# A one-core language-model tower: routed sum with one halving, weight loads moved, instruction orders and PSUM banks rearranged

**Profile.** How to read it: one execution, slowest core, us unless ns; L and a number is a source line. 1 busy time by engine, 2 the same in 40 slices (tenths; PEclk the granted TensorE clock), 3 DMA queues, 4 the chain that set the end, 5 groups by cost and what they waited for, 6 DMA issues and landing times.

```text
span 913.3 us, 20623 instructions
## 1 busy us (share of the span) xinstructions
PE 836.2 (92%) x4676; PEld 622.4 (68%) x4676; DVE 715.4 (78%) x2033; ACT 665.0 (73%) x1952; POOL 519.4 (57%) x629
## 2 busy tenths in 40 slices
PE   4368999999999999999999999999999999999994
PEld 3245767677776767677676767677676777677572
DVE  3354997978888897988888897988888897988564
ACT  2565787877878687787878687787868687787533
POOL 3440475565566575565566575565566476565556
PEclk9556999999999999999999999999999999999996
DMA  6647113031312112031312212031312202031000
GB/s 204 187 102 152 33 31 79 10 79 34 77 37 63 51 26 73 16 79 34 77 37 56 58 24 72 19 80 34 77 37 50 64 22 72 20 80 35 13 12 23
DMA packets 30861, 53.17 MB, mean 58 GB/s; under 512 B 8792, under 2 KB 16984, under 8 KB 30324
## 3 DMA queue, kind: packets, MB, share of 16 engines
q1 hardware_dynamic: 29748, 51.58, 22.1%
q0 software_dynamic: 1088, 1.31, 1.0%
HBM read 11.70 MB, written 8.39 MB: 22 GB/s over the span
## 4 chain that ended last, share of the span: by engine, by line
PE 59%; DVE 22%; issue 9%; POOL 3%; ACT 3%; DMA 2%; DVEq 1%; SPq 0%; POOLq 0%; ACTq 0%
PE ps_vec L1411 14%; PE ps_vec L1377 10%; PE ps_s L1307 6%; PE ps_o L1354 4%; DVE shared_a L1057 3%; PE ps_acc L1447 3%; PE ps_t L1326 3%; DVE shared_a L1022 3%; DVE shared_a L1035 3%; DVE arrows L1004 3%; PE ps_vec L1447 3%; PE ps_o L1447 2%; DVE shared_a L1032 2%; PE ps_turn L1447 2%; PE ps_t L1335 2%
## 5 line engine op out<-in xcount | busy, mean ns | idle before, releaser
L530 POOL TENSOR_TENSOR shared_a<-shared_a 128x512 f32<-128x512 f32 x128 | 172.7, 1349 | 25.6 <-ACT shared_a L731 19.4
L964 DVE CUSTOM_DVE_ANT_0 ps_s<-ps_s,mask 128x128 f32<-128x128 f32 x256 | 76.4, 298 | 87.3 <-PE ps_s L1307 83.0
L682 ACT ACTIVATE work<-ps_t 128x512 f32<-128x512 f32 x192 | 115.2, 600 | 25.3 <-PE ps_t L1335 19.1
L1307 PE MATMUL ps_s<-k_stack,q_stack 96*128 96x256 f32 x512 | 113.4, 305 | 18.0 <-DMA q_stack<-q_l 12.1
L530 POOL TENSOR_TENSOR shared_a<-shared_a,scaled_own 128x512 f32<-128x512 f32 x96 | 123.9, 1290 | 8.7 <-ACT scaled_own L731 1.3
L1307 PEld LDWEIGHTS ps_s<-k_stack,q_stack 96*128 96x128 f32 x512 | 91.3, 198 | 42.9 <-DMA q_stack<-q_l 14.5
L967 DVE CUSTOM_DVE_ANT_0 ps_s<-ps_s,mask 128x256 f32<-128x256 f32 x256 | 118.7, 464 | 0.0
L659 ACT ACTIVATE ps_s<-ps_s,row_min 128x256 f32<-128x256 f32 x256 | 116.4, 455 | 0.0
L1057 DVE SCALAR_TENSOR_TENSOR shared_a<-ps_acc,v_sum,shared_a 128x512 f32<-128x512 f32 x128 | 95.6, 747 | 18.9 <-PE ps_acc L1447 15.3
L657 ACT ACTIVATE ps_s<-ps_s,row_min 128x128 f32<-128x128 f32 x256 | 89.6, 350 | 22.6 <-DVE row_min L967 21.8
L1411 PE MATMUL ps_vec<-at_h,xt_h 128*128 128x512 f32 x256 | 103.7, 405 | 2.5 <-issue 1.5
(11 more groups left out here) (180 smaller groups left out, 2397.5 us busy)
## 6 DMA issues: line engine op xcount, KB each, us to landing
q_stack<-q_h SPq DMA_DIRECT2D x128, 128.0 KB, 2.3
q_stack<-q_l SPq DMA_DIRECT2D x64, 128.0 KB, 2.4
out<-shared_a SPq DMA_DIRECT2D x32, 256.0 KB, 2.0
k_stack<-k_h SPq DMA_DIRECT2D x128, 32.0 KB, 1.8
shared_a<-b_t SPq DMA_DIRECT2D x8, 512.0 KB, 6.1
shared_a<-a_t SPq DMA_DIRECT2D x2, 1024.0 KB, 7.6
k_stack<-k_l SPq DMA_DIRECT2D x64, 32.0 KB, 1.8
work<-w_q SPq DMA_DIRECT2D x4, 256.0 KB, 3.6
```

The costliest lines, as they stand in the source:

```text
L530: nc.gpsimd.tensor_tensor(result[:, t, :], last, scaled(t, r), ALU.add).then_inc(added, 1)
L682: nc.scalar.activation(dst.rearrange("p g q -> p (g q)"), ps_t[:, :], ACT.Exp, scale=-1.0).then_inc(prob_ready, 1)
L1307: mm = nc.tensor.matmul(ps_s[:, h % 2, t * S:(t + 1) * S], q_stack[0:STACK, c, g, t, :], k_stack[0:STACK, c, :], start=True, stop=True)
```

**Timings so far.**

- median of 3 runs: 914.57 us
- the profiled execution: 915.09 us, span 913.3 us
- PE busy: 836.2 us (92%)
- DVE busy: 715.4 us (78%)
- ACT busy: 665.0 us (73%)
- POOL busy: 519.4 us (57%)
- PE busy and granted clock, 25 to 50 us: 10.53 us, 0.57
- PE busy and granted clock, 50 to 75 us: 17.78 us, 0.50
- PE busy and granted clock, 75 to 100 us: 20.26 us, 0.78
- from 100 us to 812 us: clock 1.00 throughout

**Task.**

```python
h = (emb[x] @ W + b) * sqrt(512)                         # EMB 75 -> 512
# attention: 16 heads of 32, 4 key/value heads, window 256, alibi, causal
n = layernorm(h)
w = softmax(q @ k.T / sqrt(32) + alibi + mask)
h = h + (w @ v) @ Wo
# routed layer: 64 arrows of rank 16, the best 4 are taken
n = layernorm(h)
vecs = einsum('arh,bsh->bsar', A, n)                     # 64 x 16 = 1024 values per token
arrows = norm(vecs, axis=-1)
routes = one_hot(top_k(arrows, 4)).sum / 4
v = einsum('bsa,bsar->bsr', routes, vecs)                # sum over the 64 arrows
delta = einsum('bsa,ajr,bsr->bsj', routes, B, v)
h = h + n @ W.T + bias + delta
```

**Change tried.**

`sum_arrows` adds the two halves of the 1024 routed values once (to 512) instead of twice (to 256), and the reduction behind it runs over 512 values. SyncE issues block 0's stacks before load 2, and loads 3 and 4 in iteration 0 behind the first shift's stack; the residual weights' stacks move to load 2, load 7 behind block 1's second stack. On every engine the iteration's order is new, and so are the banks of several small products: `x_turn` of a block's first tile and the last two `out_chunk` pairs move from the head of an iteration to the end of the one before, and so do scores 5 and 6. The diff, cut (the rest of the orders on ScalarE, VectorE and TensorE is rearranged in the same way):

```diff
@@ -324,6 +324,9 @@
             sp.dma_start(bias_rows[:, :], bias.rearrange("(o n) -> o n", o=1).broadcast_to([P, D])).then_inc(bias_in, 16)
 
             def load_piece(i):
+                if i == 2:
+
+                    stack_residual()
                 if i == 1:
 
                     sp.wait_ge(set_pe, 1)
...
@@ -360,8 +363,9 @@
             stack_high(m_a, m_b, m_stacked)
             sp.wait_ge(set_dve, 6)
             stack_low(m_a, m_b, m_low, m_stacked)
-            stack_high(we_a, we_b, we_stacked)
-            stack_low(we_a, we_b, we_low, we_stacked)
+            def stack_residual():
+                stack_high(we_a, we_b, we_stacked)
+                stack_low(we_a, we_b, we_low, we_stacked)
 
             def stack_first(b, c):
 
...
@@ -403,6 +407,12 @@
                 f, n = b - 1, b + 1
                 attn, ffn, more = live(b), live(f), live(n)
                 fresh = more and not first(n)
+                if attn:
+                    stack_shift(b, 0)
+                if isinstance(b, int) and b == 0:
+                    load_piece(3)
+                if isinstance(b, int) and b == 0:
+                    load_piece(4)
                 if isinstance(b, int) and b == 0:
                     load_piece(5)
                 if attn:
...
@@ -411,29 +421,23 @@
                     stack_first(n, 0)
                 if isinstance(b, int) and b == 0:
                     load_piece(6)
+                if ffn:
+                    store(f, 0)
                 if more:
                     stack_last(n, 0)
+                    stack_first(n, 1)
+                    stack_last(n, 1)
                 if isinstance(b, int) and b == 0:
                     load_piece(7)
                 if more:
-                    stack_first(n, 1)
-                    stack_last(n, 1)
                     stack_first(n, 2)
+                    stack_last(n, 2)
+                    stack_first(n, 3)
+                    stack_last(n, 3)
                 if isinstance(n, int) and n == 0:
                     load_piece(2)
-                if isinstance(n, int) and n == 0:
-                    load_piece(3)
-                if more:
-                    stack_last(n, 2)
-                if ffn:
-                    store(f, 0)
+                if ffn:
                     store(f, 1)
-                if more:
-                    stack_first(n, 3)
-                    stack_shift(n, 0)
-                    stack_last(n, 3)
-                if isinstance(n, int) and n == 0:
-                    load_piece(4)
 
             iteration(-1)
             iteration(0)
...
@@ -543,53 +547,56 @@
                 f, n = b - 1, b + 1
                 attn, ffn, more = live(b), live(f), live(n)
                 fresh = more and not first(n)
-                if isinstance(b, int) and b == 0:
-                    split(0)
-                if isinstance(b, int) and b == 0:
-                    split(1)
                 if fresh:
                     double(n)
-                if attn:
-                    make_shift(b, 0)
                 if ffn:
                     add_scaled(f, 0, 0)
-                    add_scaled(f, 0, 2)
                 if isinstance(b, int) and b == 0:
                     split(2)
+                if ffn:
+                    add_scaled(f, 0, 2)
                 if fresh:
                     rstd_attn(n)
                 if ffn:
                     add_scaled(f, 0, 4)
                     add_scaled(f, 0, 6)
                     add_scaled(f, 0, 8)
-                    add_scaled(f, 0, 10)
                 if isinstance(b, int) and b == 0:
                     split(3)
+                if ffn:
+                    add_scaled(f, 0, 10)
                 if attn:
                     make_shift(b, 1)
                 if ffn:
                     add_scaled(f, 0, 12)
+                if isinstance(n, int) and n == 0:
+                    split(0)
+                if ffn:
                     add_scaled(f, 0, 14)
                     join(f, 0)
                     add_scaled(f, 1, 0)
+                if isinstance(n, int) and n == 0:
+                    split(1)
+                if ffn:
                     add_scaled(f, 1, 2)
                     add_scaled(f, 1, 4)
                     add_scaled(f, 1, 6)
                     add_scaled(f, 1, 8)
+                    add_scaled(f, 1, 10)
                 if attn:
                     rstd_ffn(b, 0)
+                if fresh:
+                    keep(n)
                 if live(n + 1):
                     gather(n + 1)
-                if ffn:
-                    add_scaled(f, 1, 10)
                 if attn:
                     rstd_ffn(b, 1)
                 if ffn:
                     add_scaled(f, 1, 12)
                     add_scaled(f, 1, 14)
                     join(f, 1)
-                if fresh:
-                    keep(n)
+                if more:
+                    make_shift(n, 0)
 
             pool.wait_ge(idx_in, 16)
             pool.wait_ge(const_pool, 10)
...
@@ -671,7 +678,7 @@
 
                 after(act, shifted, b, n_shift, 32 * p)
                 act.wait_ge(turned_shift, b * 2 + p + 1)
-                nc.scalar.copy(shift_h[:, :], (ps_turn[:, :], ps_turn[:, :])[p][0:16, 0:P]).then_inc(shifth_ready, 1)
+                nc.scalar.copy(shift_h[:, :], (ps_o[:, :], ps_turn[:, :])[p][0:16, 0:P]).then_inc(shifth_ready, 1)
 
             def prob_out(b, c, j):
                 if j == 0:
...
@@ -743,147 +750,147 @@
-                if ffn:
-                    square(f, 0, 0)
+                if isinstance(f, int) and f == 0:
+                    split(7)
                 if attn:
                     exps(b, 7)
                 if ffn:
-                    square(f, 0, 1)
                     x_hi(f, 1)
                 if attn:
                     log_sums(b, 0)
                     exps(b, 8)
+                if ffn:
+                    square(f, 0, 0)
+                if attn:
                     exps(b, 9)
-                if ffn:
-                    route_out(f, 0)
-                if attn:
-                    shift_hi(b, 0)
-                if ffn:
-                    scale_out(f, 0, 0, ps_vec[:, 1, :])
-                    scale_out(f, 0, 2, ps_o[:, :])
                 if isinstance(b, int) and b == 0:
                     split(2)
+                if ffn:
+                    square(f, 0, 1)
+                if attn:
...
@@ -929,7 +936,7 @@
             def variance(b):
                 after_apart(dve, y_done, b, 1, 1)
                 for t in range(TT):
-                    nc.vector.tensor_tensor_reduce(out=ps_o[:, :][:, t * EA:(t + 1) * EA], in0=ps_o[:, :][:, t * EA:(t + 1) * EA],
+                    nc.vector.tensor_tensor_reduce(out=ps_turn[:, :][:, t * EA:(t + 1) * EA], in0=ps_turn[:, :][:, t * EA:(t + 1) * EA],
                                                    in1=e_tok[:, t, 0:EA], scale=1.0, scalar=0.0, op0=ALU.mult, op1=ALU.add,
                                                    accum_out=var[:, t:t + 1]).then_inc(var_ready, 1)
 
...
@@ -1031,11 +1038,8 @@
                 dve.wait_ge(routed_ready, f * TT + t + 1)
                 nc.vector.tensor_tensor(routed[:, 0:AR // 2], routed[:, 0:AR // 2], routed[:, AR // 2:AR],
                                         ALU.add).then_inc(halved, 1)
-                after_apart(dve, halved, f, 2 * TT, 2 * t + 1)
-                nc.vector.tensor_tensor(routed[:, 0:AR // 4], routed[:, 0:AR // 4], routed[:, AR // 4:AR // 2],
-                                        ALU.add).then_inc(halved, 1)
-                after_apart(dve, halved, f, 2 * TT, 2 * t + 2)
-                nc.vector.tensor_reduce(out=v_sum[:, t, :], in_=routed[:, 0:AR // 4].rearrange("p (a r) -> p r a", r=R),
+                after_apart(dve, halved, f, TT, t + 1)
+                nc.vector.tensor_reduce(out=v_sum[:, t, :], in_=routed[:, 0:AR // 2].rearrange("p (a r) -> p r a", r=R),
                                         axis=AX.X, op=ALU.add).then_inc(vsum_ready, 1)
 
             def combine(f, t, r, ps):
...
@@ -1073,126 +1077,127 @@
-                if attn:
-                    minimum(b, 5)
-                if ffn:
-                    x_lo(f, 0)
-                    stats(f, 1)
-                if attn:
-                    minimum(b, 6)
-                    minimum(b, 7)
                 if ffn:
                     norm_x(f, 1)
+                if attn:
+                    minimum(b, 8)
                 if isinstance(f, int) and f == 0:
                     split(7)
                 if attn:
-                    minimum(b, 8)
-                if ffn:
+                    minimum(b, 9)
+                if ffn:
+                    x_lo(f, 1)
                     norms(f, 0, 0)
                 if attn:
-                    minimum(b, 9)
+                    minimum(b, 10)
                 if ffn:
                     norms(f, 0, 1)
+                if attn:
```

(166 more changed lines are left out.)

290 lines of the change are left out of this document (147 added, 143 removed).

**Estimate beforehand.** The prediction took TensorE as the limit in the steady blocks. From 914.6 us it subtracted 6 us for the steady blocks and 10 us for the start, giving 898.6, so 899 us, range 886 to 912.

**Outcome.** Faster: a run takes 3.7% less time than it did.

The changed kernel takes a median of 879.84 us (4 runs, 878.9 to 884.89) beside 914.62 us for the kernel before: ratio 0.9627, 95% interval 0.9592 to 0.9662, 34.8 us faster. The forecast was 899 us. The profiled execution is the longest of the four, 884.89 us, with a span of 883.1.

The account below looks back on a forecast made before the run.

Parts of the forecast that it names:

- that the time falls: Whole kernel: predicted faster with chance 0.80, the same 0.07, slower 0.13.
- the waits for combines: Steady blocks: VectorE's combine ends most of PE's visible waits before the row products into ps_vec, 17.0 us over the run.
- the bound of the steady gain: Steady blocks: PE visibly idle at most some 1.6 us per block, so a new order recovers 20 us at most.
- the start: Kernel start: GpSimd's splits (4.52, 4.48 us) and stack waits (6.91, 6.72 us), 22.6 us, of which 10 us come back.
- the sum: VectorE's routing sum: dropping the 831 ns second halving, with the 593 ns reduction doubling, gains about 0.24 us twice per block.

**Why the prediction was wrong.**

**The main cause.** The kernel became faster because the new order of the steady block, with the banks that go with it, shortened each steady block from 51.57 to 49.11 us. From the first block's transposes to the sixteenth's the profiled executions differ by 34.0 us, and the medians of the whole kernels by 34.8. With the second halving put back into the changed kernel, so that the orders and the loads alone differ from the kernel before, it took 881.77 us beside 915.01. With the loads put back instead, all but the place of one small stack, it took 882.27 us. So neither the shorter sum nor the moved loads make the gain; putting both back at once was not run, nor was the new order of one engine alone or the new banks alone.

**What in the order.** In the kernel before, TensorE waited for row products behind VectorE's in-order queue: the sums over the arrows, with 1.06 us of visible wait per block for one combine behind the second tile's sum. Taking time out of that queue paid: the single halving alone gave 17.0 us, that one combine moved ahead of the sum 9.8 us. Filling TensorE's wait paid little: three products that wait for nothing, put ahead of the first tile's late row products, gave 3.5 us (912.04 beside 915.55), and half a query product moved into the visible wait gave nothing (915.83), since that work had been filling the next wait. Nor do the gains add up: the halving with both of these moves took 903.8 us, 5.8 us more than the halving alone, and the halving with the early combine and another such move took 910.57 us. In the changed kernel TensorE no longer waits visibly for a combine between 200 and 780 us, and in a steady block the sums are off the chain of waits. That the places of the products against the sums make the gain is argued from this; no run isolates it.

**A second thing the order changed** is when VectorE and GpSimd meet. With both halvings and the new order VectorE's busy time per block is 41.58 us, against 43.45 before, for the same instructions. Two of them explain 1.78 us of that: the second halving of the second tile took 1.27 us before and 0.42 after, the scaling of the next block's embeddings (L939 before, L946 after) 1.40 and 0.47; both had met an add of GpSimd. Both stood in the queue ahead of something that TensorE waited for. How the 2.3 us per block split between these collisions and the new distance of the products from the sums was not separated by a run; that stays open.

**Right:** that the time falls, and that the waits for combines are something a new order can remove.

**Wrong, the bound of the steady gain.** This is the step that failed most. It was that PE's visible idle time, some 1.6 us per block and 20 us in all, is the most that an order can recover; 6 us was then booked for it, where the blocks gave 34.0. The block lost 2.46 us: 1.16 us of visible idle and 1.30 us of busy time for the same 292 products. In the timeline before, products whose duration reads 0.39 to 0.50 us start 0.23 us apart, and where one starts 0.58 us after the last, as row product 4 of the first tile does (420.52 and 421.10 us), no idle time shows. The Trainium skill says the same in Perfetto Trace Analysis, section "Tensor Engine Instruction (MATMUL, LD_WEIGHTS)": the profiler estimates the end of a product rather than observing it. This trace agrees: products that read 0.39 us start 0.22 us apart. Adding up the distances of starts instead of the busy time would have shown more room. An estimate from TensorE's timeline of both blocks, in which each shape of product gets the lower quartile of its own distances as its rate: the products need 46.2 of 51.57 us before and 46.5 of 49.11 after, so the lateness falls from 5.4 to 2.6 us per block.

**Wrong, the start.** The step was that 10 of 22.6 us come back when block 0's stacks go ahead of the loads; the 22.6 us were GpSimd's two splits and the waits for a stack of block 0 and one of block 1. With the loads put back the kernel took 2.4 us more by the medians, inside the noise. The 6.7 us of block 1's stack could not come back: it is issued behind load 6 in both kernels and took 7.13 us after the change. GpSimd's splits did leave the chain, but ScalarE takes its copies of pieces 2 and 3 in a fixed place of its order, before exponentials that block 0's scores need. It now waits 4.1 and 9.4 us there for loads that start later; in the profiled execution, the longest of the four, the piece of w_t took 10.19 us to land, and block 0's first transposes for the routed layer began at 99.5 us in place of 94.4. In the trace with the second halving put back, whose loads are the same, ScalarE waited 4.5 us for that piece and the transposes began at 93.2 us. So what the start is worth stays open within these few us.

**Mis-sized, the sum.** The mean of 831 ns for the second halving was taken as the price of each, which gave 0.24 us twice per block. The two differ, 0.43 and 1.27 us, and the long one was on the chain together with a semaphore's gap: in the old order the single halving took 1.1 us off each block and 17.0 us off the kernel. In the new order, where the second halving takes 0.43 and 0.42 us, the same edit takes 0.03 us per block off VectorE's busy time and 1.9 us off the kernel by the medians, inside the noise.

**What to carry to other kernels.**

When a saturated engine waits on another's in-order queue, take work out of that queue or move the awaited instruction up in it; moving work into the wait only helps if that work was not already filling the next one. Such edits need not add up, since each can make a new wait behind it. Read headroom of TensorE from the distances between starts, not from its idle time. Give an edit its price in the order in which it will run: the same halving was worth 17 us in one order and about 2 in the other. Here a load moved out of one queue's way moved its wait to the engine that consumes it at a fixed place.

**What the runs showed of the hardware.**

In these traces VectorE and GpSimd hold each other up when VectorE takes both of its operands from SBUF beside an add of GpSimd. The same VectorE instruction took 0.43 us with GpSimd idle and 1.27 us beside GpSimd's add, in one block of the kernel before (timeline of VectorE, start, us, instruction; both tiles):

```profile
418.34 0.43 DVE L1035 TENSOR_TENSOR shared_a<-shared_a 128x256 f32<-128x256 f32 x1 [0.15 <-DVE shared_a L1032]
...
434.49 0.68 DVE L1032 TENSOR_TENSOR shared_a<-shared_a 128x512 f32<-128x512 f32 x1
435.33 1.27 DVE L1035 TENSOR_TENSOR shared_a<-shared_a 128x256 f32<-128x256 f32 x1 [0.16 <-DVE shared_a L1032]
```

and GpSimd's timeline in the same block:

```profile
434.57 1.74 POOL L530 TENSOR_TENSOR shared_a<-shared_a 128x512 f32<-128x512 f32 x1
437.39 1.27 POOL L530 TENSOR_TENSOR shared_a<-shared_a 128x512 f32<-128x512 f32 x1 [1.08 <-ACT shared_a L731]
```

GpSimd's add began 0.08 us after VectorE's halving L1032 and took 1.74 us in place of 1.27; the next halving, L1035, began during that add and ended 0.29 us after it (434.57 + 1.74 = 436.31, 435.33 + 1.27 = 436.60). In both meetings the one that started first also finished first. The Trainium skill states in SBUF — State Buffer, section "Who interferes with whom", that a VectorE instruction with two SBUF inputs contends with a GpSimd instruction that reads SBUF, and that the order of issue decides who blocks. The trace agrees with these numbers. The order of the starts decides who pays here: the scaling of the embeddings took 1.40 us when GpSimd's add had started first (426.29 and 426.06 us, kernel before), while in the changed kernel it starts first and takes 0.47 us (419.72), and GpSimd's add takes 1.58 (419.77). The combine, which reads one operand from PSUM, has a mean of 0.74 to 0.75 us in every group of either kernel.

The reduction over the arrows took 593 ns for 256 values and 1043 ns for 512, 0.45 us for 256 more; the halving that it replaces took 0.43 us, so when nothing collides the edit gains only the gap between two VectorE instructions, 0.15 us in the timeline above.
